# Expert layers: activated rows in PSUM, weights and rows split elsewhere, gathers in two halves

### What is the reference?

```python
d2 = jnp.sum(xs * xs, axis=-1, keepdims=True) + jnp.sum(centroid * centroid, axis=-1)[None, :] - 2.0 * (xs @ centroid.T)
dist = jnp.sqrt(jnp.maximum(d2, 1e-12))
w, sel = jax.lax.top_k(dist, K)
w = jax.nn.softmax(w.astype(jnp.float32), axis=1).astype(x.dtype)
we = jnp.zeros((T, E), dtype=x.dtype).at[jnp.arange(T)[:, None], sel].add(w)
out = jnp.zeros_like(xs)
for e in range(E):
    h = jax.nn.silu(xs @ Wg[e] + bg[e]) * (xs @ W1[e] + b1[e])
    out = out + we[:, e:e + 1] * (h @ W2[e] + b2[e])
```

```python
hmid = jnp.einsum('th,efh->etf', x, w1) + b1[:, None, :]
hmid = jax.nn.gelu(hmid, approximate=False)
y = jnp.einsum('etf,ehf->eth', hmid, w2) + b2[:, None, :]
out = jnp.einsum('eth,te->th', y, combine)
```

### What does the change do?

In both layers the activated values stay in PSUM: the activation (layer 3) or the gated product (layer 2) is written over its own input, and both parts of the hidden values are cut from there. A pair of hidden tiles now shares a bank; in the gated layer gates and ups have a bank each. The rows of the next block are turned before the last pair. ScalarE copies the biases. Block 0's low weights are VectorE's. Result stores stand two blocks behind the row loads in SyncE's queue. All writes of first choices go before those of second choices, and the first block is loaded after the former. The eight gathers of first choices wait for the stores up to block 13, the other eight for block 14. The squares of the distance come from VectorE reductions of the rows and two matmuls. Blocks of removed lines (they stand in the listing above) and some others are left out:

```diff
-    hid_f = [st.tile(f"hid_f{i}", [FT, 2, BLOCK]) for i in range(2)]
     act_o = [st.tile(f"act{i}", [FT, BLOCK]) for i in range(2)] if gated else None
     done = [st.tile(f"done{i}", [P, 2, D]) for i in range(2)]
     back = raw[0][:, 0:2 * T * D].rearrange("p (t d) -> p t d", d=D) if gated else st.tile("back", [P, 2 * T, D])
-    sq, csq = (st.tile("sq", [P, C, NT]), st.tile("csq", [P, C, n])) if gated else (None, None)
+    csq, xsq = (st.tile("csq", [P, C, n]), st.tile("xsq", [P, T])) if gated else (None, None)
     TURNED, COUNTS, OUT = 6, 5, 4
 
...
+    def hidden_banks(j, q):
+        g = PAIRS * j + q
+        return (2 * (g % 2), 2 * (g % 2) + 1) if gated else (g % 4, g % 4)
+    def summed(j, q, u=UPS - 1):
+        return st.at('up_mm', UPS * (PAIRS * j + q) + u + 1)
...
+        sp.wait_ge(*st.at('sent0', 16 * T))
         load_rows(0)
+        sp.wait_ge(*st.at('sent1', 16 * T))
         load_rows(1)
+        def store_rows(j):
+            sp.wait_ge(*st.at('done', j + 1))
+            sp.dma_start(done_rows[j * BLOCK:(j + 1) * BLOCK].rearrange("(s p) d -> p s d", p=P), done[j % 2][:]
+                         ).then_inc(st[f'stored{j % 2}'], 16)
         for j in range(BLOCKS):
             if j + 2 < BLOCKS:
                 sp.wait_ge(*st.at('x_mm', j + 1))
                 load_rows(j + 2)
...
+            if j >= 2:
+                store_rows(j - 2)
+        store_rows(BLOCKS - 2)
+        store_rows(BLOCKS - 1)
...
+            for c in range(C):
+                mm = pe.matmul(ps[:, 1, 0:T * n].rearrange("p (t e) -> p t e", e=n), ones,
+                               csq[:, c:c + 1, :].broadcast_to([P, T, n]), start=(c == 0), stop=(c == C - 1))
             mm.then_inc(st['sq_mm'], 1)
...
+            for q in range(PAIRS):
+                g = PAIRS * j + q
                 for u in range(UPS):
...
+                    bank = hidden_banks(j, q)[u]
+                    if gated and u == 0 and g >= 2:
+                        pe.wait_ge(*st.at('gate_out', 2 * (g - 1)))
+                    elif g >= (2 if gated else 4):
+                        pe.wait_ge(*st.at('hid_lo', g - (1 if gated else 3)))
+                    if q == 0:
+                        weights_ready(pe, j, u)
+                    for a in range(2):
+                        w0 = PIECES[u][0] + (2 * q + a) * FT
+                        for c in range(C):
+                            for i, (wp, xp) in enumerate(PASSES):
+                                mm = pe.matmul(ps[0:FT, bank, a * BLOCK:(a + 1) * BLOCK], w[:, wp, w0 + c * F:w0 + c * F + FT],
+                                               x[:, xp, c, :], start=(c == 0 and i == 0), stop=(c == C - 1 and i == 2))
+                    mm.then_inc(st['up_mm'], 1)
+                if q == PAIRS - 2 and j + 1 < BLOCKS:
+                    turn_rows(j + 1)
...
+        def copy_bias(j):
+            if j >= 2:
+                a.wait_ge(*st.at('up_out', 2 * PAIRS * (j - 1)))
+            a.copy(bias[j % 2][:], raw[j % 2][:, W_ALL:]).then_inc(st['bias'], 1)
 
         for i in range(NP):
             cut(0, i)
-        rows_high(0)
+        copy_bias(0)
+        if gated:
+            rows_high(0)
         for j in range(BLOCKS):
             for q in range(PAIRS):
...
+                g = PAIRS * j + q
+                first, last = hidden_banks(j, q)
+                a.wait_ge(*summed(j, q, 0))
+                if q == 0:
+                    a.wait_ge(*st.at('bias', j + 1))
+                if gated and g >= 1:
+                    a.wait_ge(*st.at('up_out', 2 * g))
+                for m in range(2):
+                    half = ps[0:FT, first, m * BLOCK:(m + 1) * BLOCK]
+                    col = bias[j % 2][0:FT, 2 * q + m:2 * q + m + 1]
                     if gated:
...
+                        a.activation(act_o[m][:], half, ACT.Silu, bias=col).then_inc(st['gate_out'], 1)
                     else:
...
+                        a.activation(half, half, ACT.Gelu, bias=col).then_inc(st['up_out'], 1)
                 if j + 1 < BLOCKS and q < NP - 1:
                     cut(j + 1, q)
-                a.wait_ge(*st.at('up_out', ups_out(j, 2 * q + 1)))
+                    if q == 0:
+                        copy_bias(j + 1)
+                if gated and j + 1 < BLOCKS and q == PAIRS - 1:
+                    rows_high(j + 1)
+                a.wait_ge(*st.at('up_out', 2 * (g + 1)))
                 if j >= 2:
                     a.wait_ge(*st.at('o_mm', j - 1))
-                a.copy(hid[j % 2][:, 0, 2 * q:2 * q + 2, :], f[:]).then_inc(st['hid_hi'], 1)
+                a.copy(hid[j % 2][:, 0, 2 * q:2 * q + 2, :],
+                       ps[0:FT, last, :].rearrange("p (m t) -> p m t", m=2)).then_inc(st['hid_hi'], 1)
             if j + 1 < BLOCKS:
...
+        def send(i):
+            for t in range(T):
+                p.indirect_dma_start(sorted_rows, bass.IndirectOffsetOnAxis(ap=place[:, i, t:t + 1], axis=0), xn[:, t, :],
+                                     None).then_inc(st[f'sent{i}'], 16)
 
         p.wait_ge(*st.at('row_of', 1))
         read_weights(0)
         p.wait_ge(*st.at('place', 1))
         p.wait_ge(*st.at('xn', T))
         p.wait_ge(*st.at(f'cleared{L}', 16))
...
+        send(0)
+        send(1)
         read_weights(1)
-        for j in range(BLOCKS):
-            for i, (w0, w1) in enumerate(PIECES):
+        p.wait_ge(*st.at('first_lo', NP))
+        p.wait_ge(*st.at('bias', 1))
+        read_weights(2)
+        for j in range(1, BLOCKS):
+            for i in range(NP):
                 p.wait_ge(*st.at('w_hi', NP * j + i + 1))
+                w0, w1 = PIECES[i]
                 p.tensor_tensor(parts[j % 2][:, 1, w0:w1], raw[j % 2][:, w0:w1], parts[j % 2][:, 0, w0:w1].bitcast(F32),
                                 ALU.subtract).then_inc(st['w_lo'], 1)
             if j + 2 < BLOCKS:
-                p.wait_ge(*st.at('w_lo', NP * (j + 1)))
+                p.wait_ge(*st.at('w_lo', NP * j))
                 p.wait_ge(*st.at('bias', j + 1))
                 read_weights(j + 2)
-        p.wait_ge(*st.at('w_lo', NP * BLOCKS))
+        def gather(i):
+            for t in range(T):
+                if i:
+                    p.wait_ge(*st.at(f'back{t}', 16))
+                p.indirect_dma_start(back[:, 2 * t + i, :], None, done_rows[0:(BLOCKS - 1 + i) * BLOCK],
+                                     bass.IndirectOffsetOnAxis(ap=place[:, i, t:t + 1], axis=0)).then_inc(st[f'back{t}'], 16)
+        p.wait_ge(*st.at('w_lo', NP * (BLOCKS - 1)))
         p.wait_ge(*st.at('bias', BLOCKS))
         for i in range(2):
...
+            p.wait_ge(*st.at(f'stored{i}', 16 * ((BLOCKS - i) // 2)))
+        gather(0)
+        p.wait_ge(*st.at('stored0', 16 * ((BLOCKS + 1) // 2)))
+        gather(1)
...
+            v.tensor_tensor(csq[:], router[:], router[:], ALU.mult).then_inc(st['squares'], 1)
+            v.wait_ge(*st.at('xn', T))
+            for t in range(T):
+                v.tensor_tensor_reduce(back[:, t, :], xn[:, t, :], xn[:, t, :], 1.0, 0.0, ALU.mult, ALU.add,
+                                       xsq[:, t:t + 1]).then_inc(*did.up())
+            v.wait_ge(*did.now())
+            v.wait_ge(*st.at('sq_mm', 1))
+            v.tensor_tensor(we[:], ps[:, 1, 0:T * n].rearrange("p (t e) -> p t e", e=n),
+                            xsq[:].unsqueeze(2).broadcast_to([P, T, n]), ALU.add).then_inc(*did.up())
...
+        def first_low(i):
+            w0, w1 = PIECES[i]
+            v.wait_ge(*st.at('w_hi', i + 1))
+            v.tensor_tensor(parts[0][:, 1, w0:w1], raw[0][:, w0:w1], parts[0][:, 0, w0:w1].bitcast(F32),
+                            ALU.subtract).then_inc(st['first_lo'], 1)
...
+        for i in range(NP):
+            first_low(i)
+        if not gated:
+            rows_high(0)
         rows_low(0)
         for j in range(BLOCKS):
             for q in range(PAIRS):
-                f = hid_f[(PAIRS * j + q) % 2]
+                g = PAIRS * j + q
+                last = hidden_banks(j, q)[-1]
                 if gated:
...
+                    v.wait_ge(*summed(j, q))
+                    for m in range(2):
+                        half = ps[0:FT, last, m * BLOCK:(m + 1) * BLOCK]
+                        v.wait_ge(*st.at('gate_out', 2 * g + m + 1))
+                        v.scalar_tensor_tensor(half, half, bias[j % 2][0:FT, NF + 2 * q + m:NF + 2 * q + m + 1], act_o[m][:],
+                                               ALU.add, ALU.mult).then_inc(st['up_out'], 1)
+                v.wait_ge(*st.at('hid_hi', g + 1))
+                if gated:
+                    v.wait_ge(*st.at('up_out', 2 * (g + 1)))
+                v.tensor_tensor(hid[j % 2][:, 1, 2 * q:2 * q + 2, :], ps[0:FT, last, :].rearrange("p (m t) -> p m t", m=2),
+                                hid[j % 2][:, 0, 2 * q:2 * q + 2, :].bitcast(F32), ALU.subtract).then_inc(st['hid_lo'], 1)
+                if q == PAIRS - 2 and j + 1 < BLOCKS and not gated:
+                    rows_high(j + 1)
```

(75 more changed lines are left out.)

7 lines of the change are left out of this document (removed).

### What does the profiler show before the change?

The page is one execution under the profiler, slowest core; times in us unless marked ns, Lnnn a source line. Parts: engine busy times, 40 slices in busy tenths (PEclk is TensorE's granted clock), DMA queues, the critical chain, the costliest instruction groups (busy, mean ns, idle before and its releaser), DMA issues. The chain is left out here.

```text
span 4566.2 us, 99082 instructions
## 1 busy us (share of the span) xinstructions
PE 3949.9 (87%) x41016; PEld 3215.6 (70%) x41016; DVE 3075.2 (67%) x7512; ACT 2136.2 (47%) x2956; POOL 1699.7 (37%) x1719
## 2 busy tenths in 40 slices
PE   8999999648999999677999999656886999999665
PEld 6888887316888887356888888425885888888355
DVE  5777776785777777624777777663664777777644
ACT  4555554344555555122555555322443555555234
POOL 3443441202333331402656565233653333331245
PEclk9999999878999999876999999876887999999868
DMA  3212122001111110001111111002432111110034
GB/s 87 63 48 63 48 63 89 21 0 51 41 35 41 37 38 15 15 19 54 54 54 48 63 49 45 16 1 95 152 125 72 38 38 38 38 38 16 16 108 147
DMA packets 126303, 237.49 MB, mean 52 GB/s; under 512 B 10000, under 2 KB 115104, under 8 KB 122016
## 3 DMA queue, kind: packets, MB, share of 16 engines
q1 hardware_dynamic: 118464, 174.11, 12.8%
q0 software_dynamic: 7392, 57.06, 3.6%
HBM read 210.15 MB, written 20.97 MB: 51 GB/s over the span
## 5 line engine op out<-in xcount | busy, mean ns | idle before, releaser
L598 ACT COPY prob_t<-ps 128x1024 f32<-128x1024 f32 x512 | 518.2, 1012 | 1181.5 <-PE ps L485 1181.5
L485 PE MATMUL ps<-c_ident,prob 128*128 128x128 f32 (+1 forms) x6656 | 921.2, 280 | 12.4 <-ACT prob L736 10.6
L485 PEld LDWEIGHTS ps<-c_ident,prob 128*128 128x128 f32 (+1 forms) x6656 | 712.6, 141 | 204.8 <-issue 183.1
L736 ACT ACTIVATE prob<-prob,nmx 128x1601 f32<-128x1601 f32 x512 | 828.7, 1625 | 1.1 <-DVE nmx L649 1.1
L501 PE MATMUL ps<-ctx,wk 128*128 128x400 f32 (+1 forms) x3072 | 689.1, 360 | 25.8 <-DVE vals L608 18.3
L515 PE MATMUL ps<-wv,ctx 128*128 128x256 f32 x4992 | 705.4, 289 | 3.6 <-DVE vals L608 3.1
L515 PEld LDWEIGHTS ps<-wv,ctx 128*128 128x128 f32 x4992 | 618.5, 186 | 17.4 <-DVE vals L608 4.0
L640 DVE CUSTOM_DVE_ANT_0 prob<-ps,mk 128x400 f32<-128x400 f32 (+2 forms) x1024 | 526.3, 570 | 104.5 <-PE ps L473 99.7
L598 DVE COPY prob_t<-ps 128x1024 f32<-128x1024 f32 (+1 forms) x384 | 402.5, 1048 | 270.0 <-PE ps L485 270.0
L643 DVE TENSOR_SCALAR_CACHE_REDUCE prob<-ps 128x400 f32<-128x400 f32 (+2 forms) x1024 | 526.1, 570 | 85.0 <-PE ps L473 79.6
L501 PEld LDWEIGHTS ps<-ctx,wk 128*128 128x128 f32 x3072 | 535.7, 191 | 44.4 <-DVE vals L608 32.7
(11 more groups left out here) (342 smaller groups left out, 4725.5 us busy)
## 6 DMA issues: line engine op xcount, KB each, us to landing
raw_ctx<-in_ctx_t SPq DMA_DIRECT2D x120, 400.0 KB, 3.3
raw_ctx<-in_ctx_t SPq DMA_DIRECT2D x60, 402.0 KB, 5.0
raw_ctx<-in_ctx_t SPq DMA_DIRECT2D x60, 399.0 KB, 3.2
mk<-in_mask_f SPq DMA_DIRECT2D x32, 400.2 KB, 5.5
mk<-in_mask_i SPq DMA_DIRECT2D x16, 800.5 KB, 4.4
sorted<-zeros SPq DMA_DIRECT2D x2, 3840.0 KB, 19.1
rows<-sorted SPq DMA_DIRECT2D x30, 256.0 KB, 2.9
done<-done SPq DMA_DIRECT2D x30, 256.0 KB, 2.1
```

The lines of the kernel that those rows point to most:

```text
L485: mm = pe.transpose(ps[0:w, turn_bank(u, i) + a, r * P:(r + 1) * P], prob[u % 2][:, r, x * P:x * P + w], cst['ident'][:])
L598: copy(prob_t[0:w, ring(u, i), 0:nb, :], ps[0:w, turn_bank(u, i):turn_bank(u, i) + nb, :]).then_inc(st[sem], 1)
L736: a.activation(prob[h % 2][:, r, :], prob[h % 2][:, r, :], ACT.Exp, bias=nmx[:, r:r + 1], accum_out=den[h % 2][:, r:r + 1]).then_inc(st['e ...
```

### What were the times without the change?

| | us |
|---|---|
| median of 3 runs (4571.41 to 4574.48) | 4573.14 |
| profiled execution, its own time | 4567.56 |
| its span | 4566.2 |
| TensorE busy, share of the span | 3949.9, 87% |
| VectorE / ScalarE / GpSimd busy | 3075.2 / 2136.2 / 1699.7 |
| gated layer: last write of sorted rows, gather of block 1's weights issued | 3154.58, 3155.86 |
| gated layer: hidden products start, blocks 0, 1, 14 | 3168.03, 3186.96, 3427.51 |
| gated layer: first / last gather of results issued, next stage starts | 3452.10, 3470.91, 3476.00 |
| layer 3: last write of sorted rows, gather of block 1's weights issued | 4395.46, 4396.73 |
| layer 3: hidden products start, blocks 0, 1, 14 | 4406.92, 4415.97, 4524.02 |
| layer 3: last output product starts, first gather of results issued | 4530.80, 4537.52 |
| table gather, issue to landing, median, gated layer / layer 3 | 9.2, 6.3 |
| VectorE L670 in cross attention, an operation with an operand in PSUM: median, longest of 384 | 0.634, 0.637 |

### Did it help?

The edit saved 2.7% of the run time.

The changed kernel takes 4447.53 us, median of 4 runs (4443.84 to 4450.19), against 4573.81 in the runs beside it: 126.3 us less, ratio 0.9725 with a 95% interval of 0.9711 to 0.974. The prediction was 4455.

What follows compares the result with a forecast made beforehand. TensorE, not at full speed, was taken to bound the expert layers. Savings of 58 (gated blocks), 14 (last layer's blocks), 13 (squares), 15 and 6 (starts) and 14 (ends) sum to 120 us, giving 4455 us, range 4425 to 4490.

Steps and rivals of the forecast that it cites:

- The gap exists because of VectorE's split and the bias copy.: Gated layer: 3.13 us idle before each block, as VectorE's split takes 3.24 us beside GpSimd, bias copy behind it.
- The gap should shrink under one microsecond.: Gated layer: values in PSUM, bias copy on ScalarE and rows turned earlier cut the 3.13 us gap below one microsecond.
- The clock.: Gated layer: every block's first 5.58 us run at granted clock 0.50, finishing 26 matmuls; the next 5.60, at 0.97, finish 48.
- The gated block at 14.0, 58 us in all.: Gated layer: a block falls from 18.5 to 14.0 us; 13 periods times 4.5 save 58.
- The bare sum of 13.5: Gapless gated block: 72 matmuls 8.4 us, output product 4.5, turning 0.6, together 13.5.
- The block of layer 3 at 7.2.: Last layer: a block falls from 8.3 to 7.2 us; 13 times 1.1 save 14.
- The squares, 13 us.: Squares' matmuls, from 3107.93 to ScalarE's copy at 3121.82, nearly vanish, saving 13 us.
- Block 1 starts about 15 earlier: Gated layer: the first block's splits no longer stand on GpSimd behind sixteen writes, so block 1 starts about 15 us earlier.
- its 6 us: Last layer: with the first block's splits off GpSimd's queue, the start comes 6 us earlier.
- The ends, 14 us.: Ends of both layers: earlier gathers gain about 4 us per layer; less slow clock and row waiting; 14 in both.
- The strongest way to the other side: VectorE's split still stalls despite PSUM, ScalarE lengthens pairs, blocks grow 2 us: 4585 us; chance of slower 0.03.

### Why was the prediction right?

The kernel got faster by 126 us where 118 were forecast (4573 to 4455), and most of it by the mechanism that was named. The main cause: before, two VectorE operations in each gated block waited while GpSimd split weights. These were the first split of the activated values, with two SBUF operands (3.24 us instead of 0.69), and the copy of 12 bias columns right behind it (3.13 us on average). That left TensorE idle about 3 us between two gated blocks and its clock low behind the gap; these 13 blocks gave 67.4 of the 126 us. With the values alone put back in SBUF the kernel took 4503.98 us against 4447.53: 56 us, a gated block 15.95 instead of 13.32, and the split up to 6.9 us instead of 0.69. With the values in SBUF, the bias copy on VectorE and the rows turned late (turned means transposed on TensorE) it took 4524.68, and a gated block 18.12 of the 18.50 before.

- **"The gap exists because of VectorE's split and the bias copy."** Right for the two, and not all of it. With the values in SBUF and the bias copy on VectorE a gated block took 16.83 us, 3.51 of the 5.18 gained. With the bias copy alone back, a gated block took 13.46 (one timing). Turning late alone cost a gated block nothing (13.33), but added to the other two it took the block to 18.12. So the early turning is worth 1.3 us a block while VectorE is held, and nothing once it isn't: the parts of the gain don't add up one by one.
- **"The gap should shrink under one microsecond."** It vanished: TensorE is busy for all of the 173.12 us of 13 gated blocks.
- **The clock.** The forecast read a slow first stretch (26 matmuls in 5.58 us at 0.50) in every block and counted it as regained. That it follows from the gap is shown: a kernel that differs only by a 2.9 us wait of TensorE in each gated block took 4519.07 us, its clock was 0.87 again and its matmuls took 27 us longer. "Every block" was too much. In the kernel before, the 72 hidden matmuls took 11.2 to 11.5 us in five of the 13 blocks and 10.0 to 10.5 in the other eight; one of these had 36 matmuls in its first 5.58 us, at 0.75. Of the 67.4 us saved in these blocks, 40.8 are idle time and 26.7 the clock, 2.05 a block.
- **The gated block at 14.0, 58 us in all.** It came to 13.32, and 67.4 us. The bare sum of 13.5 was the better number; the half microsecond added to it had no row behind it, and was not there.
- **The block of layer 3 at 7.2.** 6.78, and 17.8 us over 12 blocks with 5.8 before them, where 14 and 6 were forecast. The table gathers did land in time, 6.2 us in the median; ScalarE waited 8.7 us for them in all, 7.6 at block 1, and TensorE 5.1 for split weights. With the values alone back in SBUF this block took 8.17 us, nearly its 8.26 before.
- **The squares, 13 us.** 12.6, over the whole stretch up to the first table gather.
- **"Block 1 starts about 15 earlier" in the gated layer: the step that failed.** It was 6.6. Block 0 did start 15.9 us earlier, 18.3 us after the first table gather instead of 34.2, as its splits had left GpSimd. But from there to block 1 the kernel before took 18.9 us and the changed one 28.2. The forecast didn't follow what the new order starts together: block 1's rows, block 1's weights and block 2's weights were asked for within 1.3 us (3142.37 to 3143.66), the rows took 13.5 us to arrive, and TensorE stood 12.1 us in the middle of block 0, because the turning of these rows now stands ahead of the last pair. Holding back block 2's weights until the rows had landed brought block 1 forward by 6.0 us; turning the rows late, so that nothing waits for them inside block 0, by 5.7 us. With either, the forecast would have missed by about 2.5 us and not 8.4. In both of these kernels TensorE still stood 7 to 8 us inside block 0, with rows turned late because ScalarE waited 10.4 us for block 1's weights ahead of its copy of block 0's hidden values. What block 1 would start at without that was not tried. Layer 3 has the same stop, 11.0 us, and still met its 6 us, a number that was forecast without a sum behind it.
- **The ends, 14 us.** 12.0 (8.0 and 4.0). The gathers start sooner, but still cost 1.25 us each, sixteen in a row, so what is gained is the start.
- **The strongest way to the other side** was that a split with one operand in PSUM still stalls. None of 75 took over 0.693 us.

So the sum of 120 us, against 122.2 between the two profiles, owes its closeness to misses that met: 9.4 us more in the gated blocks and 3.8 more in those of layer 3, 8.4 less at the start of the gated layer and 2 less at the ends. The squares, the order of the stores, the first block's splits and the gathers in two halves were not run alone; their sizes are those of the stretches in which they lie.

### What carries over to other kernels?

A VectorE operation that is several times as long as its shortest is waiting inside itself: look what GpSimd does in that time, and give the operation at most one SBUF operand before moving work around it. For a copy that alone is not enough: the bias copy had one SBUF input and waited all the same, 3.13 us for 12 columns, where ScalarE does it in 0.20. Count an idle gap on TensorE with its clock: here 2.9 us of idle cost 5.0. And when loads are moved earlier, look which of them now leave together, and what stands in order behind the one that lands last.

### What did the runs show of the hardware that we had not expected?

- A waiting VectorE operation does not always get in between two GpSimd operations that follow each other at once. In the gated layer of the kernel before it did in all 14 cases: the split took 3.23 to 3.30 us, and the second subtraction 3.53 to 3.65 instead of 3.17. With the values in SBUF it did in 3 cases of 10; in the other 7 the split waited out both subtractions and took 5.5 to 6.9 us. The traces don't show what decides. Before the run, about 3 us had been expected.
- Gaps of 2.9 us did not always give the same clock. In the kernel with the added gap, blocks started with 0.50 over the first 5.56 us in one case and 0.69 over 5.53 in another, behind gaps of 2.87 and 2.90 us. The traces don't show what decides.
- Two table gathers of about 2.2 MB each (128 rows of 4284 columns) and 256 KB of rows, all issued within 1.3 us, with 256 KB more of rows right behind: the rows took 13.5 us to arrive. With only one of the gathers in flight they took 8.3. A small load is no quick load beside a large one, even in a queue of its own. It holds for the gated blocks too, where nothing waited for it: the median row load took 2.9 us from issue to landing in the kernel before and 8.9 in the changed one, where one such load is issued 0.7 us behind a table gather of weights (3199.67 and 3198.93).
